# High and low weight parts of a spiking layer in the same PSUM columns

**Profile.** How to read it: one execution, slowest core, us unless ns; L and a number is a source line. 1 busy time by engine, 2 the same in 40 slices (tenths; PEclk the granted TensorE clock), 3 DMA queues, 4 the chain that set the end, 5 groups by cost and what they waited for, 6 DMA issues and landing times.

```text
span 601.0 us, 12033 instructions; the slowest of 8 cores (593.2 to 601.0 us)
## 1 busy us (share of the span) xinstructions
PE 558.7 (93%) x3614; PEld 535.9 (89%) x3614; DVE 546.2 (91%) x1863; ACT 367.3 (61%) x976; POOL 310.6 (52%) x492
## 2 busy tenths in 40 slices
PE   6779999999999999999989999999999999999985
PEld 6779998998989899898989899898989989899884
DVE  7558899999999999999999999999999999979875
ACT  2547764756767475766657476666747666675621
POOL 1337753666545355664535566554546665455410
PEclk8979999999999999999999999999999999999968
DMA  8913333333133343413333342323434331121000
GB/s 203 244 49 107 106 105 107 119 106 94 36 97 118 105 121 105 117 51 79 100 105 119 106 118 71 85 72 105 120 106 119 93 94 42 52 67 61 7 8 20
DMA packets 15739, 56.15 MB, mean 93 GB/s; under 512 B 2743, under 2 KB 8252, under 8 KB 12604
## 3 DMA queue, kind: packets, MB, share of 16 engines
q1 hardware_dynamic: 15676, 55.40, 32.4%
HBM read 52.25 MB, written 3.15 MB: 92 GB/s over the span
## 4 chain that ended last, share of the span: by engine, by line
issue 39%; POOL 35%; POOLq 13%; PE 5%; SPq 3%; DMA 2%; DVE 2%; ACT 0%; DVEq 0%; ACTq 0%
POOL mixed L978 21%; POOLq L942 13%; POOL halves L989 6%; POOL halves L992 5%; DMA xT<-x_cols 2%; PE f_ps L424 2%; SPq L310 2%; POOL shift L964 1%; POOL shift L956 1%; PE lif_ps L439 1%; PE t_ps L447 1%; SPq L299 0%; POOL w_parts L972 0%; SPq L289 0%; DVE bn L636 0%
## 5 line engine op out<-in xcount | busy, mean ns | idle before, releaser
L978 POOL TENSOR_TENSOR mixed<-gelu,mixed 128x192 f32<-128x192 f32 x256 | 136.6, 566 | 15.7 <-DVE mixed L788 15.3
L339 PE MATMUL f_ps<-fc_w,xT 96*128 96x196 f32 x512 | 128.9, 332 | 9.2 <-ACT gelu L510 7.2
L379 PE MATMUL f_ps<-fc_main,hT_main 128*128 128x192 f32 x512 | 130.6, 336 | 3.2 <-DVE x L801 2.9
L962 POOL TENSOR_TENSOR rstd<-var,minus_half 128x2 f32<-128x2 f32 x32 | 27.6, 864 | 202.0 <-DVE var L718 202.0
L341 PE MATMUL f_ps<-fc_w,xT 97*128 97x196 f32 x512 | 126.9, 328 | 0.0
L380 PE MATMUL f_ps<-fc_tail,hT_tail 68*128 68x192 f32 x512 | 126.4, 328 | 0.0
L339 PEld LDWEIGHTS f_ps<-fc_w,xT 96*128 96x128 f32 x512 | 89.4, 190 | 14.4 <-ACT gelu L510 12.1
L379 PEld LDWEIGHTS f_ps<-fc_main,hT_main 128*128 128x128 f32 x512 | 85.5, 191 | 6.9 <-issue 6.1
L380 PEld LDWEIGHTS f_ps<-fc_tail,hT_tail 68*128 68x128 f32 x512 | 91.6, 192 | 0.0
L341 PEld LDWEIGHTS f_ps<-fc_w,xT 97*128 97x128 f32 x512 | 91.0, 189 | 0.0
L636 DVE BATCH_NORM_STATS2 bn<-xT 96x6 f32<-96x512 f32 x128 | 79.8, 675 | 7.4 <-DMA xT<-x_cols 7.4
(11 more groups left out here) (108 smaller groups left out, 1166.6 us busy)
## 6 DMA issues: line engine op xcount, KB each, us to landing
xT<-x_cols SPq DMA_DIRECT2D x32, 768.0 KB, 7.4
xs<-x_rows SPq DMA_DIRECT2D x32, 768.0 KB, 4.7
out<-result SPq DMA_DIRECT2D x32, 96.0 KB, 4.3
w_raw<-w_t SPq DMA_DIRECT2D x1, 576.0 KB
u<-w_t SPq DMA_DIRECT2D x1, 384.0 KB
u<-w_t SPq DMA_DIRECT2D x2, 192.0 KB
fc_w<-fc_cat SPq DMA_DIRECT2D x2, 73.5 KB
fc_main<-fc_rows SPq DMA_DIRECT2D x1, 96.0 KB
```

The lines of the kernel that those rows point to most:

```text
L339: nc.tensor.matmul(f1_out[p % 2][:, a, :], cols[0:CUT, 0, tile], fc1_w[0:CUT, 0, :], start=True, stop=False)
L379: nc.tensor.matmul(f2_out[p % 2][:, a, :], hT_main[:, tile], fc2_main[:], start=True, stop=False)
L978: last = nc.gpsimd.tensor_tensor(mixed[i % 2][:, j, 0:C].rearrange("p (e u) -> p e u", e=E), gelu[i % 2][:, j, :].rearrange("p (e u) -> p ...
```

**Timings so far.**

| what | before |
|---|---|
| median of 3 runs (lowest, highest) | 601.13 us (600.78, 603.05) |
| profiled execution, span of the slowest core | 601.0 us |
| TensorE matmul busy / weight load busy | 93% / 89% |
| VectorE busy | 91% |
| ScalarE busy | 61% |
| GpSimd busy | 52% |
| VectorE idle ahead of the residual addition, ended by fc2 (L801) | 14.8 us |

**Task.**

```
def lif_multistep(x):
    def step(v, xt):
        v = v + (xt - (v - V_RESET)) / TAU
        s = heaviside(v - V_TH)
        v = V_RESET * s + v * (1.0 - s)
        return (v, s)
    _, spikes = lax.scan(step, jnp.zeros_like(x[0]), x)
    return spikes
h = jnp.einsum('tbnd,hd->tbnh', x, W1) + b1
s1 = lif_multistep(h)                        # 768 channels
y = jnp.einsum('tbnh,dh->tbnd', s1, W2) + b2 # 192 channels
s2 = lif_multistep(y)
```

**Patch.** The two weight parts of a block are multiplied one after the other into the same 192 PSUM columns, in one accumulation over twelve matmuls instead of six. The PSUM bank then holds the sum of both, VectorE's addition of the low part (`second_sums` had the other one) is gone, and the remaining addition is done where the removed one was.

```diff
-                    last = nc.tensor.matmul(lif_ps[:, 0:2 * C], spikes[:, m, n, :],
-                                            w2_parts[:, m, :, :].rearrange("p a c -> p (a c)"), start=m == 0,
-                                            stop=m == M - 1)
+                    for part in range(2):
+                        last = nc.tensor.matmul(lif_ps[:, 0:C], spikes[:, m, n, :], w2_parts[:, m, part, :],
+                                                start=m == 0 and part == 0, stop=m == M - 1 and part == 1)
                 last.then_inc(lif2_done, 1)
...
                 need("carry2")
                 dve.wait_ge(lif2_done, t + 1)
-
-                land("low sum", nc.vector.tensor_tensor(carry2[:], lif_ps[:, C:2 * C], carry2[:], ALU.add))
-
-            def second_sums(q, n):
-                need("low sum")
                 nc.vector.tensor_tensor(u2[:], lif_ps[:, 0:C], carry2[:], ALU.add).then_inc(y_read, 1)
...
                     for piece in seconds:
-                        second_sums(*piece)
                         second_spikes(*piece)
```

**Outcome.** Run time went down by 0.84%.

| what | before | after |
|---|---|---|
| median (lowest, highest) | 601.35 us (600.43, 603.79) | 595.87 us (593.26, 599.14) |
| ratio | | 0.9916, 95% interval 0.9890 to 0.9943 |
| profiled execution, span of the slowest core | 601.0 us | 596.6 us |
| spans of the eight cores in it | 593.2 to 601.0 us | 579.6 to 596.6 us |
| TensorE matmul busy / weight load busy | 93% / 89% | 95% / 91% |

The kernel became 0.8% faster. The forecast was 597 us. Runs in which the cores of one die showed a lower granted clock than the others and took longer are left out of all numbers here. In the profiled executions the mean span of the eight cores fell from 596.5 to 587.9 us, by 8.6 us, and that of the slowest core by 4.4; over all runs the mean fell by 7.3 us (595.9 to 588.6) and the median of the metric by 5.5.

What follows compares the result with a forecast made beforehand. VectorE was taken as the tighter of two nearly full engines, VectorE and TensorE. Removing 9.0 us from VectorE and getting some 5 back through TensorE gave about -4 us: 597 us, range 590 to 607.

Steps and rivals of the forecast that it cites:

- TensorE's 0.32 us gap: Steady stage: TensorE's idle time ahead of the spiking matmuls, ended by VectorE's last addition; the earlier addition should remove it.
- The removed addition as 9.0 us of VectorE time: Steady stage: one VectorE addition fewer per image, 0.28 us each, 32 times, 9.0 us off at most.
- The cost of twelve matmuls for six: Steady stage, TensorE: twelve take about 1.48 us against 1.20, 0.28 more per image, 9.0 us in all.
- What of that cost is paid: Half of TensorE's added time fits into its gaps; delayed fc matmuls make VectorE wait; some 5 us given back.
- The rival of two cycles per column: Narrow matmuls take 0.165 us each, twelve 2.0 us, 26 us more TensorE time in all; about 607 us, chance one in four.
- The end of the kernel: Where VectorE and TensorE take turns at the end, 0.3 us off and 0.3 us on cancel.

**Why the prediction was right, and what it had wrong.**

The time was right: 597 us forecast, 595.87 measured, faster by 0.8%. The way there was only partly right, and that the sum came out so near is in part luck. Below, narrow means twelve matmuls of 192 columns and wide six of 384; early means that VectorE finishes the potentials ahead of its channel statistics, as in the change, and late behind them, as before. The work of the steady stage repeats every two images, a pair; eleven pairs of it were timed on each core.

- **The main cause of the gain** is where VectorE's instructions fall against GpSimd's and TensorE's, which both the earlier place of the remaining addition and the missing addition shift. With the matmuls narrow and both additions kept, the early place alone made the kernel 1.0% faster (ratio 0.9901), as much as the whole change (0.9916). With the place left late, the missing addition alone made it 0.7% faster (0.9932). The two do not add up. With narrow matmuls and both additions the early place cut, in all 88 pairs of the eight cores, two of VectorE's instructions, from 0.66 to 0.34 us and from 1.13 to 0.63, that otherwise ran against one of GpSimd. The prediction named the earlier place and that TensorE's 0.32 us gap would go, but gave it no term of its own. The gap went, and that by itself did not pay: with the early place alone and the wide matmuls TensorE waited 0.82 to 1.54 us for VectorE's statistics a little later, where before it was 0.29 to 0.55.
- **The removed addition as 9.0 us of VectorE time** had the wrong source. The prediction took 0.28 us off every image, since VectorE hardly idles. With one addition in the late place two images took 34.30 us instead of 34.58: 0.28 us per pair, and the eleven pairs gained 3.3 us, not 6.2 (22 x 0.28). In every second image the freed time was lost at once, as the next small instruction took 0.43 us instead of 0.17, up to the end of a product of GpSimd. With the addition in the early place its removal gained nothing in the pairs on the mean (374.2 us with both, 374.4 with one): some became faster (33.5 us for 33.96) and others slower (34.3).
- **The cost of twelve matmuls for six** was sized well: 0.28 us more per image was forecast from 0.11 us per 128-column matmul, and 0.25 and 0.26 us came out, against the 1.20 and 1.15 us of six wide ones.
- **What of that cost is paid**, forecast as about 5 us through TensorE and new waits of VectorE, depends on the rest of the kernel. With the narrow matmuls put into the kernel before and nothing else, it took 1.0021 of the time before, 1.3 us more, within the interval of no change. With one addition in the early place the wide matmuls gave 591.42 us and the narrow ones, which is the change, 595.87: ratios of 0.9829 and 0.9916, whose intervals do not meet. So counted in that order the kernel gained 10 us on VectorE's side and gave 5 back, close to the forecast's 9 and 5, but not in the way it had in mind: the eleven pairs take 374.6 and 374.4 us, so the steady stage gave nothing back, and the 10 us are not the length of the removed additions: with wide matmuls and both of them kept, the early place alone gave 594.09 us (ratio 0.9882).
- **The rival of two cycles per column**, 0.165 us each and 607 us, did not come: 0.12 us each in the trace.
- **The end of the kernel** was taken as even. It is not quite: with the same work on VectorE the images behind the eleven pairs took 0.6 to 1.9 us longer with narrow matmuls than with wide ones, and at the lower clock twelve narrow ones took 2.61 us where six wide ones took 2.03.

One part stays open: where those 5 us between wide and narrow matmuls arise. In the profiled executions of the two kernels the spans of the cores are 586.8 and 587.9 us on the mean, and over all runs 585.5 and 588.6. The slowest cores differ by 7.1 us there (589.5 and 596.6). Of that, 3.3 us are a later start of GpSimd's work on the first image, which in every kernel differs by several us from core to core, 1.3 lie in the images behind the pairs, and 3.4 in the last stretch, where the mean granted clock was 0.66 against 0.78; the eleven pairs themselves took 0.8 us less. The eleven pairs of core 0 took 371.2 us in the one and 377.0 in the other, with VectorE's work the same, so the mix of fast and slow pairs (33.5 and 34.3 us) differs with VectorE's program unchanged. How much of the 5 us is owed to each was not measured. That a meeting of VectorE with GpSimd makes these two kinds of pair is read from the traces, in 80 of the 96 pairs that were looked at after the change, with the other 16 not explained; no run took GpSimd's work away to show it by an edit.

**What to carry to other kernels.**

When two engines are both nearly full, the value of a removed instruction is not its length: look first at which stretches end on it, and test its new place apart from its removal. Where VectorE instructions show two lengths for the same operation (0.63 and 1.13 us here), find what GpSimd runs beside them before counting microseconds, for time that is freed ahead of such a meeting can turn into a wait (0.17 us became 0.43 here); a shift of a quarter microsecond can be worth more than the instruction. And with many cores look at all the spans: here the mean of the cores gained 7.3 us over all runs and the slowest 5.5 in the median.

**What the hardware showed that was not expected.**

A program that ran to the same beat on all eight cores (380.6 to 380.9 us for eleven pairs) split into two beats after the change, 33.5 and 34.3 us per pair, and which of them comes goes with which of VectorE and GpSimd holds the other up at one point, where both start within 0.03 us of each other: up to there the VectorE timelines of the two kinds agree within 0.01 us. The eleven pairs took 371.2 to 376.2 us on the eight cores. The spans of the cores within a run lie further apart than before, by 5.0 to 17.0 us in nine runs, 11.4 on the mean, against 5.4 to 10.3 and 7.3 on the mean in twenty-four runs of the kernel before.

With one accumulation over twelve fp32r matmuls of 192 columns, each took about 0.12 us, the same as one of 128 or 256 columns in the same kernel (0.11 to 0.12 us start to start); six of 384 took 0.19 to 0.20 us each. So halving the width did not halve the time.
